# Scans moved two heads later, one GpSimd order, two PSUM banks swapped, and turns, splits and high-part products reordered at two layer normalisations, in a two-layer transformer kernel on eight cores

### What is the reference?

```
x = x + _L0_attn_ref(_layernorm(x), wq, wk, wv, wo)     # 32 heads of 128, 8 KV heads, rotary, scaled keys, causal
x = x + _L0_ffn_ref(_layernorm(x), gate_t, up_t, down_t, gate_s, up_s, down_s)   # 1792 wide, integer weights, silu
x = x + _L1_attn_ref(_layernorm(x), w_qkv, w_out, ...)  # 32 heads of 16, positions' slopes, causal
x = x + _L1_ffn_ref(_layernorm(x), A, B, Wr)            # scores over 64 experts, top 16, rank 16 each

_layernorm: m = mean(x); v = var(x); (x - m) / sqrt(v + eps)
```

### What does the change do?

Six edits. (1) The scans begin at step 4 and end at step 24, in place of 2 and 22. (2) In step 1 GpSimd splits its first weight piece before, not after, it splits the rotated query and adds the keys' rotation. (3) The second and third of the last four output tiles swap their banks, and their waits follow. (4) At the normalisation before the feed-forward part, the turn of tile 1 moves into the middle of output tile 3 and that of tile 2 behind it, DVE splits tile 1 before it adds tile 3, ACT rounds tile 1 ahead of normalising tile 2, the gate products of chunk 1 come ahead of the turn of tile 3, and the first products on the second half of the tokens take all high parts first. (5) At the normalisation before layer 1's attention, DVE scales the next output tile ahead of a split, and inverts for tile 3 ahead of the split of tile 2; values and the first keys start with the high part of their tokens and end with the low part behind the next turn. (6) The short fill of products behind the first turn goes from 5 to 3, and DVE reads the second values tile later.

```diff
--- before.py
+++ after.py
@@ -209,7 +209,7 @@
 
 
 SCANS = [(name, f) for f in range(FC) for name in ("gate", "up", "down")]
-SCANS_FROM, SCANS_A_STEP = 2, 2
+SCANS_FROM, SCANS_A_STEP = 4, 2
 HELD_WHOLE = 1024.0
 
 
@@ -350,7 +350,7 @@
             return self.ps_proj[:, 1, :]
         if g < KV0 - 1:
             return self.ps_out[:, 0, :]
-        return (self.ps_proj[:, 0, :], self.ps_proj[:, 1, :], self.ps_out[:, 0, :], self.ps_out[:, 1, :])[t]
+        return (self.ps_proj[:, 0, :], self.ps_out[:, 0, :], self.ps_proj[:, 1, :], self.ps_out[:, 1, :])[t]
 
 
 def attention0_phase(nc, m, ln, a, ffn, block, arena):
@@ -444,14 +444,14 @@
         for n in range(HEADS0):
             pieces = step_pieces(n)
             rotations = [x for x in step_projections(n) if x[0] != "values"]
+            if n == 1:
+                split(pieces[0])
             if 0 < n and n + QUERIES_AHEAD - 1 < HEADS0:
                 split_rotated(("query", n + QUERIES_AHEAD - 1))
             if n > 1:
                 split(pieces[0])
             if ("keys", n // PER_KV + 1) in rotations:
                 add_rotation(("keys", n // PER_KV + 1))
-            if n == 1:
-                split(pieces[0])
             if n == 1:
                 split_rotated(("keys", 1))
                 add_rotation(("query", n + QUERIES_AHEAD))
@@ -567,8 +567,8 @@
             elif heads[0] == 0 and g < KV0 - 1:
                 wait(pe, a.out_added, QT * g + t)
             elif heads[0] == 0 and t == 1:
-                pe.wait_ge(a.out_added, QT * g)
-            elif heads[0] == 0 and t < 2:
+                pe.wait_ge(a.out_added, QT * g - 1)
+            elif heads[0] == 0 and t == 0:
                 pe.wait_ge(a.rotation_scaled, len(ROTATIONS))
             elif heads[0] == 0 and t == 2:
                 pe.wait_ge(a.out_added, QT * g)
@@ -662,9 +662,10 @@
             make_out(KV0 - 1, t, [PER_KV - 1])
         make_out(KV0 - 1, 2)
         ln.turn(pe, LN_FFN0, normal[:, 0, :], ffn.ps_sum[0])
-        make_out(KV0 - 1, 3)
-        for t in range(1, 3):
-            ln.turn(pe, LN_FFN0 + t, normal[:, t, :], ffn.ps_sum[t])
+        make_out(KV0 - 1, 3, range(2))
+        ln.turn(pe, LN_FFN0 + 1, normal[:, 1, :], ffn.ps_sum[1])
+        make_out(KV0 - 1, 3, range(2, PER_KV))
+        ln.turn(pe, LN_FFN0 + 2, normal[:, 2, :], ffn.ps_sum[2])
 
     @block.vector
     def _(dve):
@@ -824,11 +825,10 @@
             if t == QT - 1:
                 ln.invert(dve, LN_FFN0 + t - 1)
                 ln.split(dve, LN_FFN0, 0, ffn.ps_sum[0])
+                ln.split(dve, LN_FFN0 + 1, 1, ffn.ps_sum[1])
             add_out(g, t)
             if 1 <= t < QT - 1:
                 ln.invert(dve, LN_FFN0 + t - 1)
-            if t == QT - 1:
-                ln.split(dve, LN_FFN0 + 1, 1, ffn.ps_sum[1])
             dve.wait_ge(a.out_added, QT * g + t + 1)
             ln.take_moments(dve, LN_FFN0 + t, t)
         ln.invert(dve, LN_FFN0 + QT - 1)
@@ -947,9 +947,10 @@
             ln.root(act, LN_FFN0 + t)
             if t == QT - 2:
                 ln.round(act, LN_FFN0, 0, ffn.ps_sum[0])
+                ln.round(act, LN_FFN0 + 1, 1, ffn.ps_sum[1])
+            if t == QT - 1:
+                ln.round(act, LN_FFN0 + 2, 2, ffn.ps_sum[2])
             ln.normalise(act, LN_FFN0 + t, t, normal[:, t, :])
-            if t >= 2:
-                ln.round(act, LN_FFN0 + t - 1, t - 1, ffn.ps_sum[t - 1])
         ln.round(act, LN_FFN0 + QT - 1, QT - 1, ffn.ps_sum[QT - 1])
 
     return normal
@@ -1069,7 +1070,20 @@
             self.nc.vector.tensor_copy(full, self.raw[:, k, w, :].rearrange("p (c n) -> p c n", c=DC)
                                        ).then_inc(self.weights_full, 1)
 
-    def make(self, pe, f, whole, half=None):
+    def make_first(self, pe, whole, half):
+
+        tokens, t, n = slice(half * SEQ // 2, (half + 1) * SEQ // 2), half * QT // 2, QT // 2
+        for part in range(2):
+            pe.wait_ge((self.ln.hi_done, self.ln.lo_done)[part], LN_FFN0 + t + n)
+            for out, w, done in ((self.ps_gate, self.gate, self.gate_made), (self.ps_up, self.up, self.made)):
+                for c in range(DC):
+                    left, right = w[0][:, 0, c, :] if whole else w[1][:, 0, c, :], self.m.operand(c, t, n)[part]
+                    last = self.nc.tensor.matmul(out[:, 0, tokens], left, right if whole else right.bitcast(F32),
+                                                 start=c == 0 and part == 0, stop=c == DC - 1 and part == 1)
+                if part == 1:
+                    last.then_inc(done, 1)
+
+    def make(self, pe, f, whole, half=None, of_two=range(2)):
 
         k, tokens = f % 2, slice(0, SEQ) if half is None else slice(half * SEQ // 2, (half + 1) * SEQ // 2)
         t, n = (0, QT) if half is None else (half * QT // 2, QT // 2)
@@ -1084,7 +1098,7 @@
         if f == FC - 1 and half == 1:
             pe.wait_ge(self.hidden_made, f)
             bank = 1 - k
-        for out, w, done in ((self.ps_gate, self.gate, self.gate_made), (self.ps_up, self.up, self.made)):
+        for out, w, done in [((self.ps_gate, self.gate, self.gate_made), (self.ps_up, self.up, self.made))[x] for x in of_two]:
             for c in range(DC):
                 terms, start, stop = ([x[:, k, c, :] for x in w], self.m.operand(c, t, n)), c == 0, c == DC - 1
                 of = product_whole if whole else product_full
@@ -1207,9 +1221,10 @@
         def chunks(whole):
 
             ffn.make(pe, 0, whole, 0)
+            ffn.make(pe, 1, whole, 0, range(1))
             ln.turn(pe, LN_FFN0 + 3, normal0[:, 3, :], ffn.ps_sum[3])
-            ffn.make(pe, 1, whole, 0)
-            ffn.make(pe, 0, whole, 1)
+            ffn.make(pe, 1, whole, 0, range(1, 2))
+            ffn.make_first(pe, whole, 1)
             ffn.make(pe, 1, whole, 1)
             add_to_sums(0, whole)
             for f in range(2, FC - 1):
@@ -1265,10 +1280,10 @@
         act.wait_ge(ffn.hidden_made, FC + 1)
         round_hidden(FC - 1, second_half)
         for t in range(QT):
+            if t > 0:
+                ln.round(act, LN_ATTENTION1 + t - 1, t - 1, ln_banks[t - 1])
             ln.root(act, LN_ATTENTION1 + t)
             ln.normalise(act, LN_ATTENTION1 + t, t, normals[t])
-            if t < QT - 1:
-                ln.round(act, LN_ATTENTION1 + t, t, ln_banks[t])
 
     @block.vector
     def _(dve):
@@ -1320,16 +1335,16 @@
         scale_out(1)
         ln.invert(dve, LN_ATTENTION1)
         add_out(1)
+        scale_out(2)
         ln.split(dve, LN_ATTENTION1, 0, ln_banks[0])
-        scale_out(2)
         ln.invert(dve, LN_ATTENTION1 + 1)
         add_out(2)
+        scale_out(3)
         ln.split(dve, LN_ATTENTION1 + 1, 1, ln_banks[1])
-        scale_out(3)
         ln.invert(dve, LN_ATTENTION1 + 2)
         add_out(3)
+        ln.invert(dve, LN_ATTENTION1 + 3)
         ln.split(dve, LN_ATTENTION1 + 2, 2, ln_banks[2])
-        ln.invert(dve, LN_ATTENTION1 + 3)
 
     return normals, ln_banks
 
@@ -1342,7 +1357,7 @@
 CHUNKS_AHEAD = 2
 
 
-WARM_TURN, KEEP_WARM, WARM_SPLIT = 5, 8, 2
+WARM_TURN, KEEP_WARM, WARM_SPLIT = 3, 8, 2
 RING1 = 4
 RESULT_AT = 2
 SPREAD_AT = 13,
@@ -1397,6 +1412,7 @@
     ps_attend, ps_out = m.banks[3], m.banks[2][:, 0, :]
 
     value_banks = ps_proj[:, 0, :], ps_proj[:, 1, :], ps_attend[:, 0, :], ps_score[:, 0, :]
+    key_bank = ps_proj[:, 0, :]
     ln_bank, ps_router, ps_rank, ps_ranksT, ps_moe = (
         m.banks[0][:, 0, :], m.banks[0][:, 1, 0:EXPERTS], m.banks[1], m.banks[2], m.banks[3])
 
@@ -1526,23 +1542,51 @@
     def _(pe):
         w1 = ffn.w1
 
-        def make_values(t, chunks=range(DC)):
-
-            pe.wait_ge(ln.lo_done, LN_ATTENTION1 + t + 1)
+        def start_values(t):
+
+            pe.wait_ge(ln.hi_done, LN_ATTENTION1 + t + 1)
             if t == 0:
                 pe.wait_ge(ffn.stage_split, len(L1_PIECES))
             pe.wait_ge(ffn.out_added, t + 1)
-            if t == 3:
-                pe.wait_ge(ln.lo_done, LN_ATTENTION1 + 1)
-            for c in chunks:
+            for c in range(DC):
+                for w in w1["wv1"]:
+                    nc.tensor.matmul(value_banks[t], m.operand(c, t)[0], w[:, c, :], start=c == 0 and w is w1["wv1"][0], stop=False)
+
+        def end_values(t):
+
+            pe.wait_ge(ln.lo_done, LN_ATTENTION1 + t + 1)
+            for c in range(DC):
+                last = nc.tensor.matmul(value_banks[t], m.operand(c, t)[1], w1["wv1"][0][:, c, :], start=False, stop=c == DC - 1)
+            last.then_inc(values_made, 1)
+
+        def make_values(t):
+
+            pe.wait_ge(ln.lo_done, LN_ATTENTION1 + t + 1)
+            pe.wait_ge(ffn.out_added, t + 1)
+            for c in range(DC):
                 last = product(nc, value_banks[t], m.operand(c, t), [w[:, c, :] for w in w1["wv1"]], c == 0, c == DC - 1)
-            if chunks[-1] == DC - 1:
-                last.then_inc(values_made, 1)
+            last.then_inc(values_made, 1)
+
+        def make_first_keys(part):
+
```

(26 more changed lines are left out.)

### What does the profiler show before the change?

The page is one execution under the profiler, slowest core; times in us unless marked ns, Lnnn a source line. Parts: engine busy times, 40 slices in busy tenths (PEclk is TensorE's granted clock), DMA queues, the critical chain, the costliest instruction groups (busy, mean ns, idle before and its releaser), DMA issues.

```text
span 583.1 us, 9798 instructions; the slowest of 8 cores (578.0 to 583.1 us)
## 1 busy us (share of the span) xinstructions
PE 559.6 (96%) x3202; PEld 463.2 (79%) x3202; DVE 396.8 (68%) x932; ACT 357.4 (61%) x872; POOL 290.1 (50%) x289
## 2 busy tenths in 40 slices
PE   7999899999999999999999999998999989889988
PEld 4877688888888888888888888877777776676676
DVE  4668677777867787787776776665565667267852
ACT  5277665565765576676656677855776754367850
POOL 5666885575955756776647665200454327200000
PEclk9999999999999999999999999999999999979999
DMA  8511342434343224243222410024688720464500
GB/s 244 162 55 31 112 129 74 126 91 110 93 125 92 91 88 147 73 125 129 59 86 56 150 50 19 2 91 112 192 220 228 221 87 1 124 172 132 174 3 18
DMA packets 36442, 62.60 MB, mean 107 GB/s; under 512 B 4748, under 2 KB 7948, under 8 KB 36263
## 3 DMA queue, kind: packets, MB, share of 16 engines
q1 hardware_dynamic: 36103, 61.43, 36.5%
q10 hardware_dynamic: 288, 0.52, 0.3%
HBM read 59.01 MB, written 2.88 MB: 106 GB/s over the span
## 4 chain that ended last, share of the span: by engine, by line
PE 76%; DVE 8%; DMA 5%; ACT 5%; issue 2%; POOL 2%; SPq 2%; DVEq 0%; ACTq 0%; POOLq 0%
PE banks L83 17%; PE banks L85 17%; PE banks L84 17%; PE banks L542 5%; PE banks L91 4%; PE banks L92 4%; PE banks L1580 2%; DMA f_stage<-in_wv 2%; DVE a_probs L687 1%; PE banks L1595 1%; PE banks L1571 1%; PE banks L1712 1%; DMA f_raw<-in_up 1%; PE banks L553 1%; PE banks L526 1%
## 5 line engine op out<-in xcount | busy, mean ns | idle before, releaser
L844 ACT ACTIVATE a_probs<-a_probs,a_least 128x512 f32<-128x512 f32 (+3 forms) x128 | 71.5, 560 | 71.4 <-DVE a_least L687 69.6
L417 POOL TENSOR_TENSOR a_rotated<-a_by_cos,a_by_sin 128x512 f32<-128x512 f32 x38 | 49.2, 1296 | 57.9 <-DVE a_by_sin L708 56.5
L694 DVE TENSOR_TENSOR a_probsT_lo<-banks,a_probsT_hi 128x512 fp32r<-128x512 f32 (+2 forms) x96 | 50.5, 554 | 26.7 <-ACT a_probsT_hi L859 26.5
L687 DVE CUSTOM_DVE_ANT_0 a_probs<-banks,a_causal 128x512 f32<-128x512 f32 (+2 forms) x96 | 50.5, 551 | 24.5 <-PE banks L85 24.2
L852 ACT ACTIVATE a_probs<-a_probs,a_inverse 128x128 f32<-128x128 f32 (+3 forms) x128 | 61.6, 552 | 8.9 <-DVE a_inverse L725 8.4
L859 ACT CAST a_probsT_hi<-banks 128x512 fp32r<-128x512 f32 (+2 forms) x96 | 42.7, 480 | 24.9 <-PE banks L542 24.8
L428 POOL TENSOR_TENSOR a_query_lo<-a_rotated,a_query_hi 128x384 fp32r<-128x384 f32 x32 | 32.5, 1016 | 50.0 <-ACT a_query_hi L874 50.0
L83 PE MATMUL banks<-xT_hi,a_wq_hi 128*128 128x512 f32 x120 | 51.9, 433 | 1.3 <-POOL a_wq_lo L411 1.3
L83 PE MATMUL banks<-a_wo_hi,a_attended_hi 128*128 128x512 f32 x128 | 52.6, 411 | 0.3 <-DVE x L713 0.3
L542 PE MATMUL banks<-ident,a_probs 128*128 128x128 f32 x320 | 51.0, 274 | 0.1
L85 PE MATMUL banks<-a_wo_hi,a_attended_lo 128*128 128x512 f32 x128 | 50.1, 392 | 0.0
(11 more groups left out here) (236 smaller groups left out, 1615.3 us busy)
## 6 DMA issues: line engine op xcount, KB each, us to landing
a_raw<-in_wq SPq DMA_DIRECT2D x32, 256.0 KB, 3.5
a_raw<-in_wo SPq DMA_DIRECT2D x32, 256.0 KB, 2.7
a_raw_whole<-in_gate SPq DMA_DIRECT2D x14, 256.0 KB, 2.8
a_raw_whole<-in_up SPq DMA_DIRECT2D x14, 256.0 KB, 2.7
a_raw_whole<-in_down SPq DMA_DIRECT2D x14, 256.0 KB, 2.7
f_raw<-in_gate SPq DMA_DIRECT2D x14, 256.0 KB, 5.1
f_raw<-in_up SPq DMA_DIRECT2D x14, 256.0 KB, 5.4
f_raw<-in_down SPq DMA_DIRECT2D x14, 256.0 KB, 4.1
```

What stands on the lines that cost most here:

```text
L417: nc.gpsimd.tensor_tensor(a.rotated[:], a.by_cos[r % 2][:], a.by_sin[r % 2][:], ALU.add).then_inc(a.rotation_added, 1)
L687: nc.vector.tensor_tensor_reduce(out=a.probs[:, slot, at:at + w], in0=src, in1=a.causal[:, SEQ - w:SEQ], scale=-float(HD0) ** -0.5, scalar ...
L694: nc.vector.tensor_tensor(a.probsT[1][:, t % 2, 0:w], a.ps_turn[:, t % 2, 0:w], a.probsT[0][:, t % 2, 0:w].bitcast(F32), ALU.subtract).the ...
L844: nc.scalar.activation(tile, tile, ACT.Exp, bias=a.least[:, slot, i:i + 1], scale=-1.0, accum_out=a.total[:, slot, i:i + 1]).then_inc(a.ex ...
```

### What were the times without the change?

| | before |
|---|---|
| median of 3 runs | 583.16 us (583.06 to 585.13) |
| profiled execution, its time | 584.88 us |
| its span, slowest core | 583.1 us (578.0 to 583.1 over the cores) |
| PE / DVE / ACT / POOL busy | 96% / 68% / 61% / 50% |
| granted TensorE clock, cores | 0.991 to 0.997 |
| PE busy in 60 to 70 us; 80 to 320 us | 8.29 of 10; 240.00 of 240 |
| PE busy in 384 to 400 us | 14.55 of 16 |
| PE busy in 476 to 500 us | 21.39 of 24 |

### What was expected?

TensorE was taken to bound the kernel, so only its gaps could be won: 1.7 + 0.8 + 2.3 = 4.8 us gave 578.4 us. A little more from 60 to 70 us made 578.1 us likeliest, range 575.8 to 580.4 us.

### Did it help?

New time over old: 0.9961, so close to no change.

| | before | after |
|---|---|---|
| median of 20 runs | 583.8 us (from 582.17) | 581.5 us (from 580.23) |
| ratio, after to before, 95% interval | | 0.9961 (0.9951 to 0.9971) |
| profiled execution, its time | 584.88 us | 581.32 us |
| its span, slowest core (all cores) | 583.1 us (578.0 to 583.1) | 579.5 us (574.6 to 579.5) |
| PE / DVE / ACT / POOL busy | 96% / 68% / 61% / 50% | 96% / 68% / 62% / 50% |

The ratio is of fast runs alone, which leaves out four of the 20 runs before (619 to 646 us) and one after (596 us). The change made the kernel faster by 0.39%, 2.3 us (1.7 to 2.9 us by the interval). The forecast was 578.1 us with a range of 575.8 to 580.4 us; counted from the 583.16 us that it started from, that is a gain of 5.1 us (2.8 to 7.4 us). Both the time of 581.5 us and the gain of 2.3 us lie outside.

A forecast was written before the change was run, and what follows sets the result against it.

The forecast's parts named there:

- Layer 1's normalisation: Normalisation before layer 1's attention: shorter loop, earlier inverse, shorter own-tile chain and two products fewer gain 2.3 us.
- the 1.2 us forecast: Layer 1's normalisation: DVE's scaling, about 0.6 us, leaves the loop from normalise to normalise twice, giving 1.2 us.
- the two products fewer: Layer 1's normalisation: two products fewer behind the own tile's turn, at 0.23 us each, gain 0.46 us.
- the spill of the keys and the transfers behind it start that much earlier, and the scores with them: Behind layer 1's normalisation: its 2.3 us gain carries through the keys' spill and transfers to the scores.
- Early steps: First steps of attention 0: GpSimd's weight split moved into idle time and later scans gain 1.7 us.
- the 1.16 us should go: Early steps: TensorE's 1.16 us wait for a weight goes, as GpSimd's 1.9 us split moves into its idle time.
- most of the 0.78 us goes too: Early steps: most of TensorE's 0.78 us wait for a DVE split goes, because the scans leave DVE there.
- steps 23 and 24 have room for them: Late in attention 0: DVE has room in steps 23 and 24 for the moved scans; no separate size given.
- The further 0.3 us that the prediction took from 60 to 70 us: Waits in 60 to 70 us, where TensorE idles 1.7 us in all, may give a little more: 578.1, not 578.4 us.
- End of attention 0: End of attention 0: the swapped bank and tile 1's earlier turn and split gain 0.8 us.
- the wait of 0.30 us at the swapped bank: End of attention 0: swapping the bank takes away TensorE's 0.30 us wait for the add to x.
- the first gate product's wait: End of attention 0: about half of the 0.96 us wait stays, as the product still needs the last add to x.

The follow-up runs named there:

- the kernel with the early edits alone: The kernel before with scans from step 4 and GpSimd's weight split ahead in step 1, nothing else changed: ratio 0.9978 (0.9967 to 0.9989).

### Why was the prediction wrong in size?

The prediction was a gain of about 5 us in three places, all of them places where TensorE waited: 1.7 us in the first steps of attention 0, 0.8 us at its end, 2.3 us at the normalisation before layer 1. The direction and the places were right. The measured gain is 2.3 us (ratio 0.9961, 0.9951 to 0.9971).

**Main cause of the measured outcome.** The time fell because TensorE lost waits in all three places, but less than forecast in two: by the lengths of the stages on the chip the early steps gave 0.77 us, the end of attention 0 gave 0.74 us and 0.41 us behind it, and the normalisation before layer 1 gave 2.06 us, of which the transfers behind it took 0.78 us back. That is 3.2 us for the 4.8 us of the prediction's sum, and the time of the slowest core shows 2.3 us of it (1.7 to 2.9 us). With the layer-1 edits put back, and only the edits of attention 0 and its end left, the mean over the eight cores' spans fell by 1.9 us; with the layer-1 edits in and five products in the fill, by 3.1 us. In the time of the slowest core the two can't be told apart (ratios 0.9960 and 0.9953, each to within 0.0017).

**Layer 1's normalisation, forecast 2.3 us, measured 2.06 us at the keys and 1.3 us at the scores.** The mechanism up to the keys was right: with DVE's scaling out of the loop, two intervals from normalise to normalise went from 4.27 to 3.57 us and from 3.83 to 3.25 us, 1.3 us for the 1.2 us forecast, and first turn to first rounded keys took 14.67 us and not 16.73 us. One term was misread: the two products fewer stand behind the first turn and not the own tile's, and the stage with them put back took 13.21 us for 13.05 us, so they are worth 0.16 us and not 0.46 us. The failed step is "the spill of the keys and the transfers behind it start that much earlier, and the scores with them". The spill did start that much earlier, but from the rounded keys to the first score took 13.37 us and not 12.59 us. The cause of the longer spill is shown: a 48 KB transfer of positions stands ahead of it in the queue and could start only 1.2 us earlier, because it waits for GpSimd's clearing; the spill took 4.65 us and not 3.1 us (medians), and with the positions issued behind the spills it took 3.0 us. The delay then moved on to the nine stacking issues behind them, which took 6.1 us for 4.3 us, so the last was issued no earlier: the slow transfer costs wherever it stands. Of the 2.06 us, 1.3 us is left in the stages.

**From 3.2 us in the stages to 2.3 us in the time: open.** The time is that of the slowest of eight cores, and what chance adds there does not shrink with the change. The first rounding of an attended head comes anywhere from 45.9 to 50.8 us over the cores of all traces here, whatever the kernel. And the granted clock falls from 2.4 to 1.2 GHz for 3.4 us at a time, more often on some cores of a run than on others: in the 19 runs of the changed kernel that the ratio uses, cores with a mean granted clock of 1.000 took 575.9 us and cores with 0.991, which three such falls make by an estimate from their length, took 578.9 us; the slowest core stood 2.5 us above the mean of the eight, in 31 runs of the kernel before, taken beside the experiments, 2.2 us. At the first turn before layer 1, behind about 2 us in which TensorE is idle, the clock fell on 13 of 40 cores with the new order and on 3 of 24 with the old one. Such a core took 14.3 to 14.8 us instead of 13.0 to 13.2 us through the stage with the new order, but 15.4 us instead of 14.7 us with the old. Whether falls also come more often with the new order these counts cannot settle; the idle time ahead of the turn is the same, 1.7 to 2.3 us. None of this is shown to take the missing 0.9 us, and the kernel with a fill of five fell by 2.7 us (1.8 to 3.7 us), which 3.2 us doesn't contradict.

**Early steps, forecast 1.7 us, measured 0.77 us.** This term was mis-sized as badly as layer 1's, and two assumptions failed. The first: "the 1.16 us should go". It went, but with a collision in its place. Shifted GpSimd instructions ran across a short DVE mask that reads two SBUF operands; in step 2 the mask took 1.02 us instead of 0.29 us, ACT's exponent and round behind it came later, and TensorE waited 0.82 us for DVE; in step 1 the mask took 0.52 us. With GpSimd's order put back the mask was 0.29 us again in both, step 1 took 9.40 us instead of 9.63 us and step 2 8.28 us instead of 9.01 us, and step 3, with the wait of 1.15 us for the weight back in it, 10.72 us instead of 9.49 us: net worth of the new order 0.29 us. Nor was all of GpSimd's idle time won, since ACT rounds the keys at its own time and GpSimd then waited 1.41 us for it. The second: "most of the 0.78 us goes too" with the scans. TensorE's wait there did not shrink but grew to 1.31 us: the round of the turned probabilities that it hangs on stands on ACT behind the round of a rotated query, and ACT waits 0.65 us for GpSimd to add that rotation (read from the order of the rows, not tested). What the scans gave is 0.47 us in step 3, where DVE no longer runs two of them (0.65 and 0.69 us) ahead of the rotation: with the scans put back the three steps took 28.59 us instead of 28.12 us. That steps 23 and 24 have room for them held: heads 3 to 31 took 310.5 us in both. The further 0.3 us that the prediction took from 60 to 70 us was counted twice, for the 1.7 us of idle time there already hold the 1.16 us.

**End of attention 0, forecast 0.8 us, measured 0.74 us.** Right, term by term: the wait of 0.30 us at the swapped bank is gone, and the first gate product's wait went from 0.96 to 0.52 us and is now for the last add to x. A further 0.41 us behind it, up to the first down product, was not in the forecast. TensorE's wait for tile 3's normal (0.29 us before) went, and the products on high parts start ahead of the split. The edits at this place carry both: the kernel with the early edits alone took 12.0 and 9.17 us there, the one with these edits too, and the layer-1 edits put back, 11.25 and 8.81 us. No run takes the bank, the turns and the high parts apart.

**The rival.** The prediction's strongest case against itself was that the transfers ahead of layer 1's scores end at a time of their own and only the first two places count, less a microsecond, 581.6 us. Measured: 581.5 us. That the numbers meet is luck. The rival's gain is 1.6 us from 583.16 us, the measured one 2.3 us from 583.8 us; the transfers did not end at a time of their own but took back 0.8 us of 2.06 us, and waits in steps 23 and 24 did not come.

### What carries over to other kernels?

When a stage ahead of a chain of transfers is shortened, look at what else stands in the queue ahead of the first transfer and what that waits for: a transfer ahead of it that moves less takes part of the gain back, here 0.8 us of 2.06 us, and issuing it later only moved the delay. Filling another engine's idle time shifts everything behind it; look for short instructions of DVE with two operands in SBUF that a shifted GpSimd instruction would now meet, and price such a collision at the whole rest of the GpSimd instruction. And for a time that is the slowest of eight cores, judge gains of 1 us by stage lengths and by the mean of all cores' spans, and not by the time alone.

### What did the runs show of the hardware?

- DVE's mask with two SBUF inputs on 128x128 elements takes 0.29 us when GpSimd is idle at its start and otherwise ends 0.15 us after GpSimd's instruction, with a spread of 0.02 us in all but one case of each trace; it takes up to 1.42 us in these traces. The same mask with one input in PSUM is not lengthened.
- The transfer of positions into three partitions moves at 12 to 24 GB/s with 6 to 18% of the DMA engines' time, and what is issued behind it takes longer. Two stretches of it alone in the kernel before (core 5):

```profile
498.30:499.30 1.00, 1.00 (x10) 1.00 (x9) 0.16 (x1) 0.69 (x1) 1.00 (x2) 1.00 0.08 12
499.30:499.90 0.60, 0.60 (x4) 0.47 (x4) 0.60 (x2) 0.37 (x1) 0.07 (x1) 1.00 0.18 24
```

  The stretches ahead of and behind the spill's issue in the changed kernel (core 0):

```profile
495.80:496.50 0.70, 0.70 (x5) 0.56 (x4) 0.70 (x2) 0.37 (x1) 0.70 (x2) 1.00 0.06 12
496.50:497.50 1.00, 1.00 (x6) 0.81 (x5) 0.81 (x2) 0.00 (x0) 0.35 (x1) 1.00 0.25 49
497.50:498.50 1.00, 1.00 (x6) 0.77 (x6) 0.00 (x0) 0.00 (x0) 0.00 (x0) 1.00 0.98 322
...
500.50:501.14 0.64, 0.64 (x5) 0.51 (x4) 0.00 (x0) 0.00 (x0) 0.00 (x0) 1.00 0.13 41
```

  The spill moves at 322 GB/s while all engines work, and its last 0.64 us at 41 GB/s, when their share of time is 0.13. By the Trainium skill, DMA: Bandwidth & Descriptors, section Why a DMA increments its semaphore by 16 and not by 1, a transfer uses the largest number of engines up to 16 that divides the slowest dimension of both its sides. For three partitions that makes three, an estimate from that page. The shares of 6 to 18% agree with few engines at work; no row here counts them.
- A fall of the granted clock to 1.2 GHz for 3.4 us at the same place comes on some cores and not on others with the same program and the same idle time ahead of it.
